# Self attention of a perceiver layer: queries and keys projected channel-first, rotary partners exchanged by DMA

### Which function is being tuned?

```python
def attn(x, qkv_w, qkv_b, out_w, out_b):      # x: [32, 32, 256], already normalised
    qkv = (x @ qkv_w + qkv_b).reshape(B, S, 3, 16, 64).transpose(2, 0, 3, 1, 4)
    q, k, v = qkv
    q, k = rope(q), rope(k)
    #   rope: t0, t1 = even and odd channels of a head; cos, sin by row and channel pair
    #   r0 = t0 * cos - t1 * sin ; r1 = t1 * cos + t0 * sin
    p = softmax(einsum('bhqd,bhkd->bhqk', q, k) / 8)
    out = einsum('bhqk,bhkd->bhqd', p, v)
    return merge_heads(out) @ out_w + out_b
```

### What does the change do?

Queries and keys are projected with the weights stationary, in pieces of 128 channels (two heads) for a pair of tiles, 256 rows moving; queries and keys of a piece share a bank. The columns of the projection weights and their bias are reordered on the host so that within a head the 32 even channels come before the 32 odd ones. A piece has channels on partitions, so that the bias is a value per partition and the partner channel lies 32 partitions away. ScalarE copies a piece with its bias to SBUF, SyncE exchanges the partner blocks with four DMAs of 32 partitions into a ring of four slots, VectorE forms (piece + bias) x cosine from PSUM, and GpSimd multiplies the exchanged copy by the signed sine and adds it. Three of the first eight pieces are rotated by VectorE. The 16 transposes of a tile and the copies after them are gone, and so is the rotation of the bias that GpSimd did during the cross attention. The order in a step changes: all four pieces come ahead of the mix and the values ahead of the output; the values use banks 3 and 4, the output bank 2.

```diff
+PAIR = 2 * P
+STEPS = TT // 2
+SLOTS = 4
+PIECES = STEPS * HP
+XTB, OTB, VB, QB = 5, 2, 3, (6, 7, 0, 1)
+DVE_PIECES = (3, 5, 7)
...
+            def swap(n):
+
+                sp.wait_ge(s["tq_ready"], n + 1)
+                if n >= SLOTS:
+                    sp.wait_ge(rot_done[n % SLOTS], n // SLOTS)
+                for i in range(BT):
+                    to, of = i * S, (i ^ 1) * S
+                    sp.dma_start(sw[to:to + S, n % SLOTS], tq[of:of + S, n % SLOTS]).then_inc(sw_in[n % SLOTS], 16)
+
+            for n in range(PIECES):
+                if n == 2 * HP:
+                    for i in range(RING):
+                        load_shared(i // (HS // P), i % (HS // P), i)
+                swap(n)
...
+            def rotate(n):
+
+                slot, par = n % SLOTS, n // HP % 2
+                pool.wait_ge(sw_in[slot], 16 * BT * (n // SLOTS + 1))
+                half = sw[:, slot].rearrange("p h (b s) -> p (h b) s", s=S)
+                nc.gpsimd.tensor_tensor(half, half, rope_sin[:].unsqueeze(1).to_broadcast([P, 4 * BT, S]), ALU.mult).then_inc(s["sin_done"], 1)
+                turns[0] += 1
+                pool.wait_ge(s["sin_done"], turns[0])
+                pool.wait_ge(s["rope_ready"], n + 1)
+                nc.gpsimd.tensor_tensor(qkT[par][:, n % HP], qkT[par][:, n % HP], sw[:, slot], ALU.add).then_inc(rot_done[slot], 1)
...
+            for n in range(HP):
+                if n not in DVE_PIECES:
+                    rotate(n)
...
+            for t in range(TT - 2):
+                for n in range(HP + 4 * t, HP + 4 * t + 4):
+                    rotate(n)
+                if t + 2 < TT - 1:
+                    add_bias(t + 2)
...
+            def piece(n):
+
+                slot = n % SLOTS
+                act.wait_ge(s["qk_ps"], n + 1)
+                if n >= SLOTS:
+                    act.wait_ge(sw_in[slot], 16 * BT * (n // SLOTS))
+                for h in range(2):
+                    ins = nc.scalar.activation(tq[:, slot, h], ps[:, QB[n % 4], h * PAIR:(h + 1) * PAIR], ACT.Identity,
+                                               bias=bqk[:, h * HP + n % HP:h * HP + n % HP + 1])
+                ins.then_inc(s["tq_ready"], 1)
...
+            def rope(n):
+
+                dve.wait_ge(s["tq_ready"], n + 1)
+                cos = rope_cos[:].unsqueeze(1).to_broadcast([P, 2 * BT, S])
+                for h in range(2):
+                    ins = nc.vector.scalar_tensor_tensor(qkT[n // HP % 2][:, n % HP, h].rearrange("p (b s) -> p b s", s=S),
+                                                         ps[:, QB[n % 4], h * PAIR:(h + 1) * PAIR].rearrange("p (b s) -> p b s", s=S),
+                                                         bqk[:, h * HP + n % HP:h * HP + n % HP + 1], cos, ALU.add, ALU.mult)
+                ins.then_inc(s["rope_ready"], 1)
+
+            def rotate(n):
+
+                slot = n % SLOTS
+                dve.wait_ge(sw_in[slot], 16 * BT * (n // SLOTS + 1))
+                half = sw[:, slot].rearrange("p h (b s) -> p (h b) s", s=S)
+                nc.vector.tensor_tensor(half, half, rope_sin[:].unsqueeze(1).to_broadcast([P, 4 * BT, S]), ALU.mult).then_inc(s["sin_dve"], 1)
+                dve.wait_ge(s["sin_dve"], DVE_PIECES.index(n) + 1)
+                dve.wait_ge(s["rope_ready"], n + 1)
+                nc.vector.tensor_tensor(qkT[n // HP % 2][:, n % HP], qkT[n // HP % 2][:, n % HP], sw[:, slot], ALU.add).then_inc(rot_done[slot], 1)
...
+            def tile_step(t, meanwhile=None):
+                if t < TT - 2:
+                    rope(HP + 4 * t)
+                    rope(HP + 4 * t + 1)
+                if t + 4 < TT:
+                    tile_norm(t + 4)
                 below_max(t)
-                if not first:
+                if t < TT - 2:
+                    rope(HP + 4 * t + 2)
+                    rope(HP + 4 * t + 3)
+                if t > 0:
                     mixed_lo(t - 1)
-                if first:
-                    tile_lo(t + 2)
-                    probabilities(t)
-                else:
                     dve.wait_ge(s["ao_ps"], t)
-                    probabilities(t, meanwhile or (lambda: tile_lo(t + 2)))
-                    if not meanwhile:
-                        add_out(t - 1)
-
+                probabilities(t, (lambda: tile_lo((t + 3) // 2)) if t in (1, 3) else meanwhile)
+                if t > 0 and not meanwhile:
+                    add_out(t - 1)
...
+            for n in range(4):
+                rope(n)
+            second_norm(2, TT)
+            rope(4)
+            rope(5)
+            rotate(3)
+            rope(6)
+            rope(7)
+            rotate(5)
             tile_lo(1)
-            norm_stats(2, TT, s["x1_ready"], lambda t: t + 1)
+            rotate(7)
...
+            def project(n):
+
+                turn, j = n // HP, n % HP
+                if n < HP:
+                    pe.wait_ge(s["x1_ready"], min(n + 1, 4))
+                if j == 0:
+                    pe.wait_ge(s["xtT_ready"], turn + 1)
+                if n >= 4:
+                    pe.wait_ge(s["rope_ready"], n - 3)
+                if n >= HP and n % 4 < 2 and n >= HP + 8:
+                    pe.wait_ge(s["ao_ready"], 2 * ((n - HP) // 4 - 1))
+                for h in range(2):
+                    for k in range(KD):
+                        w = (slice(None), k, slice(h * HA * DA + j * P, h * HA * DA + (j + 1) * P))
+                        x = (slice(None), k, slice(turn * PAIR, (turn + 1) * PAIR))
+                        ins = parts(ps[:, QB[n % 4], h * PAIR:(h + 1) * PAIR], (wqkv_hi[w], xT_hi[x]), (wqkv_lo[w], xT_lo[x]), k == 0, k == KD - 1)
+                ins.then_inc(s["qk_ps"], 1)
+
+            def project_values(t):
+
+                if t == 0:
+                    pe.wait_ge(s["x1_ready"], TT)
+                else:
                     pe.wait_ge(s["sc_ready"], t)
-                for j in range(2 * HP):
-                    ins = nc.tensor.transpose(ps[:, 2 + j // 4, (j % 4) * P:(j % 4 + 1) * P],
-                                              rot[:, j // 4, (j % 4) * P:(j % 4 + 1) * P], ident[:])
-                    if j % 4 == 3:
-                        ins.then_inc(s["qkT_ps"], 1)
+                for i in range(VC):
+                    for k in range(KD):
+                        cols = slice(2 * HA * DA + i * CH, 2 * HA * DA + (i + 1) * CH)
+                        x = (slice(None), k, slice(t * P, (t + 1) * P))
+                        ins = parts(ps[:, VB + i], (xT_hi[x], wqkv_hi[:, k, cols]), (xT_lo[x], wqkv_lo[:, k, cols]), k == 0, k == KD - 1)
+                    ins.then_inc(s["va_ps"], 1)
...
+                for done in rot_done:
+                    pe.wait_ge(done, HP // SLOTS * (t // 2 + 1))
+                pe.wait_ge(s["va_ready"], (t + 1) * VC)
+                pe.wait_ge(s["xtT_ready"], min(t // 2 + 2, STEPS))
+                if t >= 2:
+                    pe.wait_ge(s["x2_ready"], t - 1)
+                qk = qkT[t // 2 % 2][:, :, :, t % 2 * P:(t % 2 + 1) * P]
...
-            def tile_step(t, par, first=False, nxt=True, nxt2=True):
-                heads_t(t, first)
-                if nxt:
-                    project_first(t + 1, isinstance(t, int) and t < 2)
+            def tile_step(t):
+                if t < TT - 2:
+                    project(HP + 4 * t)
+                    project(HP + 4 * t + 1)
                 head_scores(t)
-                if not first:
-                    if nxt:
-                        pe.wait_ge(s["rope_ready"], t * 2 * QKC + 4 * QKC)
-                    head_mix(t - 1, 1 - par, isinstance(t, int) and t == 1)
-                if nxt:
-                    for i in range(VC):
-                        project_values(t + 1, i)
-                if nxt2:
-                    pe.wait_ge(s["sc_ready"], t + 1)
-                    tile_t(t + 2, par)
-                if not first:
-
-                    pe.wait_ge(s["va_ready"], t * VC + VC + 1 if nxt else t * VC + VC)
+                if t < TT - 2:
+                    project(HP + 4 * t + 2)
+                    project(HP + 4 * t + 3)
+                if t > 0:
+                    head_mix(t - 1)
+                if t in (1, 3):
+                    tile_t((t + 3) // 2)
+                project_values(t + 1)
+                if t > 0:
                     head_out(t - 1)
 
             pe.wait_ge(s["bout_ready"], 1)
-            tile_t(0, 0)
-            project_first(0, True)
-            for i in range(VC):
-                project_values(0, i)
-            tile_t(1, 1)
-            tile_step(0, 0, first=True)
-            tile_step(1, 1)
-            with pe.Fori(1, 3) as i:
-                tile_step(i * 2, 0)
-                tile_step(i * 2 + 1, 1)
+            tile_t(0)
+            for n in range(HP):
+                project(n)
+            tile_t(1)
+            project_values(0)
+            for t in range(TT - 2):
+                tile_step(t)
...
```

(146 more changed lines are left out.)

120 lines of the change are left out of this document (30 added, 90 removed).

### Where does the old version spend its time?

The page is one execution under the profiler, slowest core; times in us unless marked ns, Lnnn a source line. Parts: engine busy times, 40 slices in busy tenths (PEclk is TensorE's granted clock), DMA queues, the critical chain, the costliest instruction groups (busy, mean ns, idle before and its releaser), DMA issues.

```text
span 630.0 us, 12819 instructions
## 1 busy us (share of the span) xinstructions
PE 601.2 (95%) x4080; PEld 502.7 (80%) x4080; DVE 493.9 (78%) x846; ACT 340.9 (54%) x802; POOL 417.7 (66%) x428
## 2 busy tenths in 40 slices
PE   5999999999999988899999999899999999999997
PEld 5788888888888886788888787688888888888884
DVE  6599999999999879977777978574777777777763
ACT  4687777777777612443433356664444444444440
POOL 4577675767999945467765691186777777777930
PEclk9999999999999999899999999999999999999998
DMA  7211212121212003000000001018865556555301
GB/s 240 109 52 50 75 50 75 50 75 53 72 54 71 1 1 84 2 2 1 1 0 0 18 17 35 0 52 188 179 150 140 135 136 139 150 150 137 97 1 67
DMA packets 37592, 45.76 MB, mean 73 GB/s; under 512 B 6592, under 2 KB 28608, under 8 KB 37440
## 3 DMA queue, kind: packets, MB, share of 16 engines
q1 hardware_dynamic: 37568, 45.46, 27.0%
HBM read 44.14 MB, written 1.31 MB: 72 GB/s over the span
## 4 chain that ended last, share of the span: by engine, by line
PE 84%; DVE 10%; ACT 4%; issue 2%; DMA 1%; DVEq 0%
PE ps L1237 21%; PE ps L1238 20%; PE ps L1239 20%; PE ps L1302 5%; PE ps L1290 5%; PE ps L1317 5%; ACT sc L692 2%; PE ps L1426 2%; PE ps L1436 2%; DVE rsin L985 1%; DVE rcos L980 1%; DVE oT_lo L1021 1%; DVE pTd L1015 1%; DVE rot L992 1%; DVE smax L996 1%
## 5 line engine op out<-in xcount | busy, mean ns | idle before, releaser
L511 POOL TENSOR_TENSOR w_hi<-w_raw,ones 128x256 fp32r<-128x256 f32 x80 | 74.5, 931 | 66.8 <-PE ps L1239 66.8
L1111 DVE TENSOR_TENSOR wqkv_lo<-hid,wqkv_hi 128x512 fp32r<-128x512 f32 x80 | 72.9, 948 | 56.2 <-ACT wqkv_hi L771 56.1
L513 POOL TENSOR_TENSOR w_lo<-w_raw,w_hi 128x256 fp32r<-128x256 f32 x80 | 84.4, 1055 | 6.3
L771 ACT ACTIVATE wqkv_hi<-hid 128x512 fp32r<-128x512 f32 x80 | 46.6, 625 | 76.7 <-PE ps L1239 76.3
L412 POOL TENSOR_TENSOR probs<-probs,rsum 128x512 f32<-128x512 f32 x32 | 49.2, 1537 | 36.4 <-DVE rsum L892 36.4
L1179 DVE TENSOR_TENSOR hid<-hid,cwb 128x512 f32<-128x512 f32 x64 | 71.9, 1161 | 0.8 <-ACT hid L762 0.6
L499 POOL TENSOR_TENSOR rot<-rcos,rbias 128x512 f32<-128x512 f32 x28 | 36.0, 1286 | 54.7 <-DVE rcos L980 54.7
L762 ACT ACTIVATE hid<-ps,hbias 128x512 f32<-128x512 f32 x72 | 49.7, 690 | 33.6 <-PE ps L1239 33.2
L876 DVE SCALAR_TENSOR_TENSOR cT_lo<-c_raw,nclT,cT_hi 128x256 fp32r<-128x256 f32 x64 | 66.6, 1079 | 1.1 <-ACT cT_hi L589 1.1
L1237 PE MATMUL ps<-wqkv_hi,w_hi 128*128 128x512 f32 x160 | 63.9, 399 | 0.0
L1239 PE MATMUL ps<-wqkv_hi,w_lo 128*128 128x512 f32 x160 | 63.9, 399 | 0.0
(11 more groups left out here) (201 smaller groups left out, 1687.4 us busy)
## 6 DMA issues: line engine op xcount, KB each, us to landing
cwb<-cw_scratch SPq DMA_DIRECT2D x64, 256.0 KB, 3.9
c_raw<-in_keys_t SPq DMA_DIRECT2D x32, 256.0 KB, 2.7
w_raw<-in_L_ffn_w SPq DMA_DIRECT2D x64, 128.0 KB, 3.5
wraw<-in_L_attn_qkv_w SPq DMA_DIRECT2D x24, 128.0 KB, 2.4
w_raw<-in_L_ffn_sw SPq DMA_DIRECT2D x16, 128.0 KB, 2.6
resid<-in_x SPq DMA_DIRECT2D x2, 512.0 KB, 4.4
w_raw<-in_qk_bias SPq DMA_DIRECT2D x1, 1024.0 KB, 4.7
wraw<-in_L_attn_out_w SPq DMA_DIRECT2D x8, 128.0 KB, 2.6
```

Of the source, the lines that this page charges most:

```text
L511: nc.gpsimd.tensor_tensor(hi, raw, one, ALU.mult).then_inc(s["ffn_hi_ready"], 1)
L513: return nc.gpsimd.tensor_tensor(lo, raw, f32(hi), ALU.subtract)
L1111: nc.vector.tensor_tensor(h_lo[par][:, cols], hid[par][:, cols], f32(h_hi[par][:, cols]), ALU.subtract)\
```

### How fast was the old version?

| | |
|---|---|
| median of the launches | 631.24 us |
| the profiled execution | 631.77 us, its span 630.0 us |
| busy over the span | TensorE 95%, VectorE 78%, GpSimd 66%, ScalarE 54% |
| first transposes of heads to those of tile 7 | 245.6 us to 372.4 us, 18.1 us a step |
| 290 to 350 us, busy of 60 us | TensorE 58.1, VectorE 44.1, GpSimd 38.9, ScalarE 27.2 |
| granted clock, 290 to 350 us | 1.00; lowest 10 us of the stage 0.83 (260 to 270 us) |
| loads of 128 KB, issue to landing | 2.4 us (projection weights), 3.5 us (routed experts) |
| work of 128x256 | ScalarE copy out of PSUM 0.39 us, VectorE 0.41 us |

### What did the forecast say?

TensorE was taken to set the pace, busy 58.1 of 60 us. From 631.2 us, 13.3 us of transposes go, 6.5 us return at the start and 1 us in net waits: 625.4, say 625 us, range 619 to 631 us.

### Did it help?

The edit saved 0.7% of the run time.

The changed kernel takes 626.58 us (median, 626.18 to 626.99), the kernel before 631.2 us: a ratio of 0.993, 95% interval 0.9917 to 0.9943. It is faster by 4.6 us, in the direction and within the range forecast (625 us, 619 to 631).

The account below looks back on a forecast made before the run.

Parts of the forecast that it names:

- Half-width matmuls cost no more: Query and key projection on TensorE: twice as many matmuls at half width, 0.12 us apart against 0.23 us, no dearer.
- The transposes are worth 8 x 1.66 = 13.3 us: TensorE, each of 8 tiles: 16 transposes of a rotated tile, 1.66 us a set, fall away, all on the path.
- Other waits that go are worth 2 us: Step ends: waits that disappear with the change, 2 us gained, set against 3 us of new waits.
- waits for a pair's last piece cost 3 us: Every second step, where a fresh pair's last piece is wanted: 1 us lost in each of three pairs.
- The start: Before the first scores: eight exchanged pieces, about 2.4 us of issuing each; scores at about 258 us, 6.5 us given back.
- TensorE would be ready by 249 us: Before the first scores: TensorE done with their pieces, tile 0's values and two pieces ahead by about 249 us, then 9 us idle.

### Why was the prediction right?

The forecast was 625 us and the change took 626.58 us, 4.6 us less than before. The main cause: 16 transposes a tile left TensorE, which sets the pace. Put back into the changed kernel they cost 14.5 us (641.06 us against 626.58 us). Most of that was given back: 7.6 us ahead of the first scores, because eight pieces of queries and keys must now be exchanged before they can start, and 3.8 us in the last two tiles.

- *Half-width matmuls cost no more (0.12 us against 0.23 us apart).* Right. Step for step, the scores of tiles 4 and 5 lie 15.68 us apart, 18.02 us before; a dearer projection would have shown there.
- *The transposes are worth 8 x 1.66 = 13.3 us.* Right; put back they cost 14.5 us by the medians and 12.3 us by the spans of the traced executions (637.5 against 625.2 us), and 1.72 us in a step without waits (17.40 us against 15.68 us).
- *Other waits that go are worth 2 us, waits for a pair's last piece cost 3 us.* Both terms were undersized: 1 us lost in all was forecast, 1.9 us were gained. The waits ahead of the scores of tiles 2, 4 and 6 are 1.13, 0.32 and 3.33 us, 4.8 us in all. The largest has no projection of new pieces to cover it: GpSimd's eight passes for the last four pieces ran without a gap from 342.25 us and ended at 353.5 us, and the scores began at 353.85 us. Two transfers a piece in place of four left 2.70 us of this wait. From the scores of tile 0 to those of tile 6 the kernel gained 14.8 us. Two pieces' projection done ahead of the first scores is 2.9 us of it (24 matmuls 0.12 us apart), six sets of transposes 10.0 us; the 1.9 us left over are net of the 4.8 us, so some 6.7 us of old waits and slow clock went: before, TensorE idled 2.07 us ahead of the transposes of tile 1, those took 3.16 us against 1.91 us elsewhere, at a granted clock of 0.83 from 260 to 270 us, and it idled about half a microsecond ahead of each output. The first of these in the kernel before:

```profile
260.45 3.16 PE L1426 MATMUL ps<-ident,rot 128*128 128x128 f32 x16 [2.07 <-issue]
```

- *The start: issuing a piece takes 2.4 us, the first scores come at 258 us, and 6.5 us are given back.* The mechanism was right and its end too early. The issuing measured 2.6 us a piece, 20.6 us for eight, from 237.0 us on. To that the landing (2.0 us), VectorE's rotation of the last piece (1.9 us) and the hand-over (0.4 us) had to be added in full: 261.9 us. TensorE had 8.1 us of idle time in three waits, 4.02, 2.33 and 1.77 us, and after the first of them six matmuls of 512 columns came 0.43 us apart in place of 0.23 us. Against before, the first scores are 8.8 us later with 1.2 us more work done (2.9 us of pieces less 1.66 us of transposes), so 7.6 us were lost and not 6.5 us. That SyncE sets this end was shown in a kernel where VectorE normalises four of the six tiles later: with four transfers a piece the first scores came at 261.97 us, with two of twice the partitions at 256.26 us, and the time went from 629.9 us to 623.29 us.
- *TensorE would be ready by 249 us, with nothing of VectorE's in the way.* Wrong step. The sum was short by itself: without the waits and the slow matmuls the two pieces ahead would have been done near 252 us, an estimate from this trace (260.1 us less 4.02, 2.33 and about 1.5 us). And VectorE's norm of six tiles, stretched by GpSimd, held the second pair's transposes until 249.64 us and its low part until 256.9 us, and TensorE was through with the two pieces ahead near 260.1 us. With two transfers a piece in place of four and nothing else changed, this chain took over: the first scores came at 264.33 us, and the kernel stayed at 627.35 us.
- *The last two tiles.* Not foreseen. From the scores of tile 6 to the mix of tile 7 the kernel before takes 27.53 us and the changed one 29.65 us, although a set of transposes is gone there too: 2.1 and 1.66 us, 3.8 us of new waits. The traces show 6.9 us of idle TensorE in it against 3.4 us before; the largest new ones are 1.69 us ahead of the output of tile 5, 1.58 us ahead of the first projection of the shared experts and 1.40 us ahead of a later one. The chain of waits runs through VectorE and ScalarE in this stretch; no run took it apart. Nor did one take apart the 0.9 us gained in the experts.

In one account by the two traces: 13.3 us of transposes and 1.9 us of waits and slow clock and 0.9 us in the experts gained, 7.6 us at the start and 3.8 us in the last two tiles lost, which is 4.8 us but for rounding, the difference of the spans. The gain and the late start were foreseen by their causes. That the time came within 1.6 us of the forecast is luck in part: 4.7 us more of old waits went than forecast and 0.9 us in the experts came on top, while 1.1 us more at the start, 1.8 us more ahead of the pairs and 3.8 us in the last two tiles were lost.

### What carries over to other kernels?

When a transpose on the busiest engine is replaced by an exchange through DMAs, count the issues of the first batch as a chain of their own, and add the last landing and the work after it; here 32 issues at 0.64 us outlasted everything else. Fewer, wider transfers of the same bytes shorten that chain, but they pay only together with the next chain behind. Halving the issues alone gained nothing (627.35 us against 626.58 us), moving VectorE's normalisation of four tiles behind the first scores alone lost 3.3 us, and both together gained 3.3 us (623.29 us). The two kernels with half the issues exchange the wrong partners; one that exchanges the right ones with two issues a piece was not run. The Trainium skill, "DMA: Bandwidth & Descriptors", section "Issuing engines are not separate DMA queues", says that issuing from several engines saves only the issuing sequencer's time; that time is what closed the start here, 0.64 us a transfer against 2.0 us to land, but no run here issued from a second engine.

### What the hardware did that was not expected

- VectorE and GpSimd disturb each other far more than their busy shares tell. Two like operations of VectorE on 128x6 took 1.24 us, begun 0.05 us after a pass of GpSimd, and 0.17 us, begun 0.02 us ahead of the next pass; normalising a pair of tiles took 0.74 us with GpSimd idle, 1.56 us in the changed kernel and 2.51 us with half the issues, where GpSimd had no gaps. GpSimd's pass grew too, from 1.27 to 1.62 us, where an addition of VectorE was under way. The Trainium skill, "SBUF — State Buffer", section "SBUF: two separate sides", describes the pair of ports that the two share as an exclusive lock held for the whole instruction, with the loser blocked, for an instruction of VectorE with two inputs in SBUF or in a two-port mode; the trace agrees: two short operations that began at 245.69 and 246.55 us ended at 246.52 and 247.79 us, and GpSimd's passes, of about 1.3 us, at 246.49 and 247.76 us.
- With TensorE's waits moved, the clock was another. With only the order ahead of the first scores changed, or only VectorE relieved there, TensorE was busy 6.1 and 5.5 of the 10 us from 250 us on and the granted clock was 0.68 and 0.66 in that stretch, against 0.85 in the changed kernel, busy 7.7 us. In both the clock sank again in the 10 us from 350 us on, to 0.83 (1.00 in the changed kernel), after a wait of 3.3 us of a length that the changed kernel has there too. Their idle time ahead of the first scores was not longer: 7.4 and 7.6 us against 8.1 us. Why the clock sank in those two and not in the other isn't shown, nor is how much of their time it cost: they took 629.06 and 629.9 us against 626.58 us.
- A transfer of 64 KB landed in 2.0 us and one of 128 KB, of twice the partitions, in 2.3 us, and the issue of either took 0.59 or 0.60 us (medians). For the same bytes, half the issues brought the first scores 5.7 us forward once VectorE was out of the way.
